# Attention scores as products of 64 contraction rows each, four heads of masked keys per half

## What was changed

The queries and the masked keys are no longer multiplied over 128 partitions at once. The keys are masked to the heads' places within a half of 64 partitions: the mask has four columns instead of eight (column j is 1 on the partitions of head j and of head j+4), so KTm has 400 columns per group instead of 800. Product i of a group takes partitions 64i to 64i+63 of the queries and of KTm as its contraction and writes the same bank, columns and heads as before. One small addition on GpSimd, at the start of the kernel, makes the mask.

```diff
+PT = P // 2
+HT = PT // KPH
...
+        tile_mask = place("tile_mask", [P, HT])
...
-        KTm = place("KTm", [P, NB, HB, S])
+        KTm = place("KTm", [P, NB, HT, S])
...
+            own(pool.tensor_tensor(tile_mask[:, :], head_mask[:, 0:HT], head_mask[:, HT:HB], ALU.add))
...
                 for i in range(2):
-                    m = nc.tensor.matmul(bank[2 * u + i][0:S, 0:4 * S], qT[:, u, :],
-                                         KTm[:, u, 4 * i:4 * i + 4, :].rearrange("p h s -> p (h s)"),
+                    rows = slice(i * PT, (i + 1) * PT)
+                    m = nc.tensor.matmul(bank[2 * u + i][0:S, 0:HT * S], qT[rows, u, :],
+                                         KTm[rows, u, :, :].rearrange("p h s -> p (h s)"),
                                          start=True, stop=True)
...
                         dve.scalar_tensor_tensor(KTm[:, g, :, :],
                                                  bank[4][:, (NB + g) * S:(NB + g + 1) * S]
                                                  .rearrange("p (o s) -> p o s", o=1)
-                                                 .to_broadcast([P, HB, S]), kbT[:, g:g + 1],
-                                                 head_mask[:, :].rearrange("p (h o) -> p h o", o=1)
-                                                 .to_broadcast([P, HB, S]), ALU.add, ALU.mult).then_inc(k_sb, 1)
+                                                 .to_broadcast([P, HT, S]), kbT[:, g:g + 1],
+                                                 tile_mask[:, :].rearrange("p (h o) -> p h o", o=1)
+                                                 .to_broadcast([P, HT, S]), ALU.add, ALU.mult).then_inc(k_sb, 1)
```

More of the change, by code:

```diff
@@ L448, in build @@
         N_CROSS = 6
-        NPOOL = 19
+        NPOOL = 20
         N_ATTW = 3 * KC + 1
```

## The program it belongs to

```python
Q = (hs @ q_w + q_b).reshape(B, S, H, HD).transpose(0, 2, 1, 3)
K = (hs @ k_w + k_b).reshape(B, S, H, KPH).transpose(0, 2, 1, 3)
V = (hs @ v_w + v_b).reshape(B, S, H, KPH).transpose(0, 2, 1, 3)
scores = jnp.einsum('bhsk,bhtk->bhst', Q[..., :KPH], K) / math.sqrt(KPH)
attn = jax.nn.softmax(scores, axis=-1)
ao = jnp.einsum('bhst,bhtv->bhsv', attn, V)
...
mla_out = ao @ o_w + o_b
probs = jax.nn.softmax(mla_out @ router_w + router_b, axis=-1)
topw, topi = jax.lax.top_k(probs, TOPK)
```

## The kernel as it stood

| | |
|---|---|
| median of 3 runs | 1220.74 us |
| the profiled execution, own time | 1220.83 us |
| its span in the profile | 1219.1 us |
| TensorE matmul busy | 1098.1 us (90%) |
| VectorE busy | 854.9 us (70%) |
| ScalarE busy | 579.8 us (48%) |
| TensorE busy in 550 to 582 us of the span | 31.71 of 32.00 us |
| VectorE, ScalarE busy there | 22.13 us, 14.13 us |
| granted TensorE clock there | 1.00 |

### One profiled run, no edit

How to read it: one execution, slowest core, us unless ns; L and a number is a source line. 1 busy time by engine, 2 the same in 40 slices (tenths; PEclk the granted TensorE clock), 3 DMA queues, 4 the chain that set the end, 5 groups by cost and what they waited for, 6 DMA issues and landing times.

```text
span 1219.1 us, 21200 instructions
## 1 busy us (share of the span) xinstructions
PE 1098.1 (90%) x6788; PEld 903.1 (74%) x6788; DVE 854.9 (70%) x2004; ACT 579.8 (48%) x1292; POOL 261.5 (21%) x219
## 2 busy tenths in 40 slices
PE   2598999986999989999999929999999999999993
PEld 2466666654666668878888718999998998998993
DVE  3545555536999976667776548888887888888881
ACT  1233444425666634444444415564564565556550
POOL 1150000003666630222222220111111111111111
PEclk9899999997999999999999958999999999999997
DMA  7543322318993000110011457778868868778754
GB/s 188 141 165 101 97 97 97 97 49 238 381 382 112 0 12 1 28 28 27 27 27 51 121 156 255 239 227 244 250 209 249 261 196 261 235 222 252 237 141 125
DMA packets 124079, 189.77 MB, mean 156 GB/s; under 512 B 35032, under 2 KB 36284, under 8 KB 123976
## 3 DMA queue, kind: packets, MB, share of 16 engines
q1 hardware_dynamic: 113544, 170.09, 42.4%
q0 software_dynamic: 10496, 19.18, 8.4%
HBM read 137.02 MB, written 55.49 MB: 158 GB/s over the span
## 4 chain that ended last, share of the span: by engine, by line
PE 66%; DVE 12%; SPq 5%; ACT 5%; DMA 5%; issue 5%; POOL 1%; DVEq 1%; ACTq 0%; POOLq 0%
PE bank L1002 7%; PE bank L1195 6%; PE bank L1196 6%; PE bank L1197 6%; PE bank L1211 6%; PE bank L1213 6%; PE bank L1212 6%; PE bank L1087 4%; DMA ctx<-in_ctx_dram 4%; DVE Wel L1397 3%; PE bank L1161 2%; PE bank L1055 2%; PE bank L1064 2%; PE bank L1103 2%; ACT att L834 2%
## 5 line engine op out<-in xcount | busy, mean ns | idle before, releaser
L1195 PE MATMUL bank<-mTh,w1l 128*128 128x256 f32 x640 | 182.2, 285 | 4.7 <-DVE w1l L1596 4.7
L1196 PE MATMUL bank<-mTl,w1h 128*128 128x256 f32 x640 | 182.2, 285 | 0.0
L1197 PE MATMUL bank<-mTh,w1h 128*128 128x256 f32 x640 | 182.1, 285 | 0.0
L708 POOL DMA_INDIRECT total<-y_t,row_i x40 | 65.8, 1644 | 420.5 <-DVE y_t L1623 407.8
L681 POOL TENSOR_TENSOR We<-We,W_hc 128x512 f32<-128x512 f32 x64 | 100.1, 1594 | 241.6 <-ACT We L794 241.6
L904 ACT ACTIVATE w2h<-raw 128x512 fp32r<-128x512 f32 x160 | 99.4, 621 | 109.8 <-PE bank L1213 108.1
L1195 PEld LDWEIGHTS bank<-mTh,w1l 128*128 128x128 f32 x640 | 123.9, 194 | 5.8 <-issue 5.1
L1211 PE MATMUL bank<-w2h,h1l 128*128 128x512 f32 x320 | 126.4, 395 | 0.0
L1213 PE MATMUL bank<-w2h,h1h 128*128 128x512 f32 x320 | 124.7, 390 | 0.0
L1212 PE MATMUL bank<-w2l,h1h 128*128 128x512 f32 x320 | 124.5, 389 | 0.0
L1196 PEld LDWEIGHTS bank<-mTl,w1h 128*128 128x128 f32 x640 | 123.9, 194 | 0.7
(11 more groups left out here) (206 smaller groups left out, 2359.7 us busy)
## 6 DMA issues: line engine op xcount, KB each, us to landing
raw<-in_L_ffn_w_dram SPq DMA_DIRECT2D x40, 1024.0 KB, 8.0
raw<-in_L_ffn_w_dram SPq DMA_DIRECT2D x20, 2048.0 KB, 9.1
lists<-zeros SPq DMA_DIRECT2D x12, 2560.0 KB, 21.3
ctx<-in_ctx_dram SPq DMA_DIRECT2D x16, 768.0 KB
xs<-lists SPq DMA_DIRECT2D x20, 512.0 KB, 8.0
ctx<-in_ctx_dram SPq DMA_DIRECT2D x16, 512.0 KB
b_t<-in_L_ffn_b_dram SPq DMA_DIRECT2D x20, 256.0 KB, 8.3
x_all<-in_x_dram SPq DMA_DIRECT2D x4, 800.0 KB
```

What stands on the lines that cost most here:

```text
L1195: nc.tensor.matmul(bank[f % 2][:, 0:TR], wl, mTh[p][:, c, :], start=(c == 0), stop=False)
L1196: nc.tensor.matmul(bank[f % 2][:, 0:TR], wh, mTl[p][:, c, :], start=False, stop=False)
L1197: m = nc.tensor.matmul(bank[f % 2][:, 0:TR], wh, mTh[p][:, c, :], start=False, stop=(c == KC - 1))
```

## Expected

TensorE was taken to bound the attention step nearly throughout, except during VectorE's maxima and ScalarE's first exponentials. Gains of 2.8 us (14 steps) and 0.7 us (first two) made 3.5 us, so 1217.2 us, range 1213.5 to 1224.0 us.

## On the chip

Run time went up by 2.6%.

The changed kernel takes 1253.23 us (median of 4 runs, 1244.77 to 1255.0) beside 1220.51 us of the kernel before (median of 4 runs, one more than above). The ratio, taken over all these runs, is 1.0255, with a 95% interval of 1.0208 to 1.0302; the two medians alone would give 1.0268. It is slower by 2.5%, where a gain of 0.3% was forecast.

The account below looks back on a forecast made before the run.

Parts of the forecast that it names:

- the sum: Attention stage: 14 steps with routing at about 0.2 us plus 0.7 us for the first two, 3.5 us together, so 1217.2 us.
- Halving the masked keys (KTm): VectorE's writing of KTm, 32 instructions of 1042 ns: about 1 us less per step, little of it counting in steady steps.
- The halves of the array were to overlap: First group's score passes on TensorE: only neighbouring passes of different halves overlap, so 0.36 us goes.
- The array was to run empty at each change of shape: TensorE around the score products: about 0.14 us set against the overlap's gain, leaving about 0.2 us.
- At most 0.29 us per step could be won: VectorE's maxima waited only 0.29 us for the scores, after routing until then; this caps the gain per step.
- the 14 steps that the sum counted: Attention steps with routing, each to gain about 0.2 us, 2.8 us together.
- the 0.7 us for the first two steps: First two attention steps, without routing, the first's scores waiting for KTm: a gain of 0.7 us together.
- The way to the slower side: Score groups: no overlap, array empties before and after each; about 0.35 us in 14 steps, 1225 us; slower given 0.18.

## Review

### Why the prediction was wrong

The main cause of the slowdown is TensorE's granted clock. Between the first and the last score product, it fell from 1.00 to 0.85 on average, to half speed about once per step (a step is one batch). That stretch took 26 us longer, of the 32 us in all. The step that failed was a silent one: the sum (1217.2 us, a gain of 3.5 us) took every duration at the clock of the kernel before, and so put the price of a falling clock at nothing. The runs showed some 31 us in its place.

What lowers the clock is that the scores keep less of the array at work. Four findings speak for it:

- With the score products issued twice over, which undoes nothing but the saving of TensorE's time, the clock was 1.00 again and the kernel took 1224.43 us instead of 1253.23 us.
- With the same number and length of passes as before the change, but all on one half of the array, the clock fell most and the kernel took 1306.48 us. The same passes on all 128 rows took 1223.37 us at full clock. TensorE was busy without a gap in the slow one.
- With products on all 128 rows but half as many columns, no tiles at all, the clock fell too and the kernel took 1249.31 us, about the same loss as the change.
- TensorE's idle time isn't it: with only the second group repeated, TensorE had no idle time between 480 and 700 us, the clock there was 0.84 and the kernel took 1262.15 us.

How far the clock falls isn't explained by this alone. The changed kernel, the one with all scores on rows 0 to 63 and the one with half the columns do the same number of score columns times rows. Yet between 480 and 700 us the first had a clock of 0.86 and the second of 0.75, and they took 1253.23 and 1306.48 us. Whether the order and spread of the work in time makes the difference, or which rows are used, stays open.

The Trainium skill, "TensorE: Matmul & The Clock Gate", section "What's actually happening", says that a clock gate passes half or all of the pulses by how busy the engine has been recently. The two levels agree with the traces. In these runs, the clock did not follow the busy time of the profile, which was 4.00 of 4.00 us in stretches where it fell to half.

Point by point:

- Halving the masked keys (KTm) was to take about 1 us per step off VectorE, and to count for little. It took 0.84 us (two instructions of 1042 ns became 624 ns), and alone it changed nothing (1.0015 of the time before, 0.9998 to 1.0032). Right; halving the columns takes 40% off, not half.
- The halves of the array were to overlap only where passes of different halves are neighbours, a gain of 0.36 us per group. They overlap fully: four passes ended within 0.92 us instead of 1.57 us, 0.65 us less. The gain was put too low.
- The array was to run empty at each change of shape, about 0.14 us. The sixteen small products behind a tiled group take 1.52 us in the chain of waits instead of 1.34 us, so 0.18 us at the change behind a group. Right in kind, and near in size; the change ahead of a group wasn't measured by itself. The Trainium skill, "TensorEngine Tiling (Array Packing)", section "Key Properties", says that switching the tiling mode drains the engine and that tiles execute in parallel; these rows agree with both.
- At most 0.29 us per step could be won, as VectorE's routing would then hold back the maxima. Steps without a fall took 15.80 us with tiles (the second group repeated) and 15.81 us with short products without tiles, against 16.13 us before: 0.33 us. Right in kind, but the cap was 0.04 us too low. With a full clock, the 14 steps that the sum counted would by this estimate have brought 4.6 us, where 2.8 us was forecast for them; the 0.7 us for the first two steps no run shows by itself.
- The way to the slower side was to be that the halves don't overlap, for 1225 us. They do overlap, and the loss came from elsewhere. Neither the range nor this rival looked at the clock, although the profile showed it at 1.00, where it had something to lose.

The books balance roughly, by estimate: 14 steps at 0.33 us less would have left the stretch of 242 us at 237 us; it took 268 us, so the falls cost some 31 us. At a clock of 0.85 over 268 us, the array missed 40 us of full-speed time, not all of it on the chain.

### What to carry to other kernels

In a stage that lives off short products (here of 17 or 8 columns, and transposes of 100 x 100), the few long ones on all rows may be what keeps TensorE's clock up. Before making them shorter, or giving them fewer rows, price the stage at half clock as a rival of its own, and put the saved time where it can shorten the chain, only after that. When a change slows a kernel, read the granted clock by stretches of a few us before the waits: here TensorE was idle for as long as before (3.7 us of 220 us, before 3.5 us), while its clock went from 1.00 to 0.86.

### What the runs showed of the hardware

- The clock can fall with TensorE busy all the time. With both score products on the same 64 rows, it was busy for 220 of 220 us between 480 and 700 us, and the profile gave it a clock of 0.75:

```profile
480.00:700.00 220.00, 220.00 (x1264) 163.75 (x1262) 106.30 (x406) 73.39 (x232) 40.40 (x39) 0.75 0.07 19
```

- Work of no use can be free, or better: products repeated with the same values took 29 us off a kernel, because they held the clock at 1.00. They don't always help: with only the second group's products repeated, the kernel took 1.0302 of the time before, against 1.0255 without any repeat. The intervals of these two overlap (1.028 to 1.0325, and 1.0208 to 1.0302), so that the repeat cost something is not shown, only that it brought nothing.
- It stays open whether products on 64 rows that overlap keep the clock up less well than products on 128 rows for the same time. With a short first group and a whole second one, the tiled kernel took 1.0302 of the time before, at a clock of 0.84 between 480 and 700 us, and the one without tiles 1.0000, at 0.94 in the longest of its executions. The two also differ in the change of shape on either side of a group (0.18 us behind it), and the falls may depend on where a step's thin part comes to lie in time.
